# Attention on one core: the products of probabilities and values in four bursts instead of three

**Trace summary.** How to read it: one execution, slowest core, us unless ns; L and a number is a source line. 1 busy time by engine, 2 the same in 40 slices (tenths; PEclk the granted TensorE clock), 3 DMA queues, 4 the chain that set the end, 5 groups by cost and what they waited for, 6 DMA issues and landing times. The chain is left out here.

```text
span 1431.6 us, 32278 instructions
## 1 busy us (share of the span) xinstructions
PE 1352.4 (94%) x10628; PEld 1013.6 (71%) x10628; DVE 975.2 (68%) x1924; ACT 726.6 (51%) x1243; POOL 277.9 (19%) x563
## 2 busy tenths in 40 slices
PE   5979999999899999999988799999999999999998
PEld 4866666666577655666648778888788888878886
DVE  5857888888522788888868757676756656665555
ACT  2323777777622377777762345444444353344444
POOL 4101112322210123333332402010212221000000
PEclk9996999999999599999997799999999999999999
DMA  8993567677376356776733010000000000000000
GB/s 274 369 387 98 146 166 183 177 177 173 102 235 217 85 149 159 176 184 178 177 109 121 1 35 1 1 0 1 1 1 1 1 1 0 1 15 30 15 30 30
DMA packets 103724, 150.57 MB, mean 105 GB/s; under 512 B 44192, under 2 KB 54048, under 8 KB 103392
## 3 DMA queue, kind: packets, MB, share of 16 engines
q1 hardware_dynamic: 102752, 148.71, 36.9%
q0 software_dynamic: 896, 0.92, 0.3%
HBM read 85.62 MB, written 63.44 MB: 104 GB/s over the span
## 5 line engine op out<-in xcount | busy, mean ns | idle before, releaser
L879 DVE TENSOR_REDUCE block_max<-bank 128x4 f32<-128x512 f32 x640 | 408.0, 683 | 95.5 <-PE bank L936 94.7
L853 ACT ACTIVATE attn_probs<-bank 128x512 f32<-128x512 f32 x640 | 348.2, 598 | 188.6 <-PE bank L936 185.9
L1312 PE MATMUL bank<-xt_sb,expert_parts_sb 128*128 128x512 f32 (+1 forms) x1536 | 367.2, 398 | 3.9 <-POOL tail_ones L1450 2.4
L1312 PEld LDWEIGHTS bank<-xt_sb,expert_parts_sb 128*128 128x128 f32 x1536 | 287.5, 189 | 72.0 <-POOL tail_ones L1450 2.5
L943 PE MATMUL bank<-k,q 48*128 48x512 f32 (+3 forms) x1024 | 313.2, 403 | 19.5 <-PEq L277 9.3
L956 PE MATMUL bank<-q,k 49*128 49x512 f32 (+3 forms) x1024 | 301.1, 371 | 2.2 <-DMA q<-q_parts 0.8
L1322 ACT ACTIVATE spare<-bank,ffn_bias 128x512 f32<-128x512 f32 x256 | 175.5, 688 | 214.5 <-PE bank L1312 187.2
L1331 DVE SCALAR_TENSOR_TENSOR spare<-spare,ffn_share 128x512 f32<-128x512 f32 x224 | 167.1, 756 | 117.9 <-ACT spare L1322 117.3
L956 PEld LDWEIGHTS bank<-q,k 49*128 49x128 f32 x1024 | 164.8, 192 | 100.1 <-ACT attn_probs L853 89.0
L936 PE MATMUL bank<-later,pick 64*128 64x128 bf16 (+2 forms) x1280 | 203.9, 244 | 0.0
L943 PEld LDWEIGHTS bank<-k,q 48*128 48x128 f32 x1024 | 171.2, 198 | 40.1 <-DVE block_max L879 23.4
(11 more groups left out here) (136 smaller groups left out, 1483.1 us busy)
## 6 DMA issues: line engine op xcount, KB each, us to landing
k<-k_parts SPq DMA_DIRECT2D x128, 192.0 KB, 3.6
q<-q_parts SPq DMA_DIRECT2D x128, 192.0 KB, 3.8
weighed<-attn_raw SPq DMA_DIRECT2D x64, 256.0 KB, 2.0
q_parts<-qkv_out_parts SPq DMA_DIRECT2D x16, 512.0 KB, 4.7
k_parts<-qkv_out_parts SPq DMA_DIRECT2D x16, 512.0 KB, 4.7
attn_v_rows<-v_rows SPq DMA_DIRECT2D x64, 128.0 KB, 3.5
spare<-weighed SPq DMA_DIRECT2D x32, 256.0 KB, 3.8
q_parts<-conv_out_parts SPq DMA_DIRECT2D x16, 512.0 KB, 2.8
```

The source lines that it names most:

```text
L853: act.activation(probs[r % 2][:, u, :], exp_bank[exp_bank_of(r, u)][:, :], ACT.Exp, scale=SCALE).then_inc(s_exp_read, 1)
L879: dve.tensor_reduce(out, blocks, AX.X, ALU.max).then_inc(s_max_read, 1)
L1312: mm = pe.matmul(self.unit_bank[u % 4][:, :], self.sh.expert_parts[wi][:, k, e, m * P:(m + 1) * P], self.sh.xt[:, xi, k, bass.ds(S * b, S) ...
```

**Starting point.**

| what | value |
| --- | --- |
| time, median of three | 1432.77 us |
| time of the profiled execution | 1433.18 us |
| its span | 1431.6 us |
| TensorE busy | 1352.4 us, 94% |
| VectorE busy | 975.2 us, 68% |
| ScalarE busy | 726.6 us, 51% |
| products of probabilities and values, L985 | 2048 matmuls, 133.3 to 747.2 us |

**Reference program.**

```python
def _causal_attn(q, k, v):
    scale = 1.0 / math.sqrt(q.shape[-1])
    scores = jnp.einsum('bthd,bshd->bhts', q, k) * scale
    scores = jnp.where(mask, scores, -jnp.inf)      # lower triangle
    attn = jax.nn.softmax(scores, axis=-1)
    return jnp.einsum('bhts,bshd->bthd', attn, v)
...
ctx = _causal_attn(q, k, v)
conv_out = conv(ctx) + conv_b
ctx2 = _causal_attn(conv_out, k, v)
out = ctx2 @ out_w.T + out_b
```

**Change tried.** One table changes: after which unit of a step which key tiles are multiplied. Tile 0 moves from unit 2 to unit 1, tiles 1 and 3, which shared a burst after unit 5, become bursts after units 4 and 6, and tile 2 stays after unit 8.

```diff
-WEIGH_AT = {2: (0,), 5: (1, 3), 8: (2,)}
+WEIGH_AT = {1: (0,), 4: (1,), 6: (3,), 8: (2,)}
```

**Outcome.** Slower: a run takes 1.7% more time than it did.

The time rose from 1433.88 us to 1458.62 us, both medians of four runs (1456.39 to 1462.08 after), so by 24.7 us. The ratio is 1.0167, with a 95% interval of 1.0137 to 1.0197. The profiled execution took 1456.39 us, 23.2 us more than that of before. An execution that lies more than 1.5% above the fastest of its kernel is left out of every comparison.

The account below looks back on a forecast made before the run. TensorE was taken to bound the two attentions. From 1432.8 us, 17.4 us for one more burst in 62 groups less 2 us of shorter waits gave 1448 us, range 1439 to 1455, with a 0.86 chance of slower.

Parts of the forecast that it names:

- TensorE as the limit: In both attentions TensorE sets the end: busy 99.19 of 100 us in the first, VectorE 83.16 and ScalarE 73.08.
- The fixed cost of a burst: Each burst in a group costs TensorE 0.28 us whatever its columns; one more burst in 62 groups adds 17.4 us.
- The credit for waits: Maxima's matmuls wait for block_max about 0.24 us a group; shorter gaps spread TensorE's output, giving back about 2 us.
- the sum: For the whole kernel, 1432.8 us plus 17.4 for the added bursts minus 2 for waits gives 1448 us.
- The strongest way to the other side: Burst behind unit 1 saves 0.34 us a group against 0.28 paid, for about 1429 us; chance of faster 0.08.

**Why the direction of the prediction was right and its size too small.**

**The main cause.** Splitting one burst in two adds a turn of TensorE from scores to products and back in each group, and TensorE is the engine that sets the pace of the attention. In the traces a steady group went from 8.24 to 8.55 us with the change, and this makes 17.2 of the 23.2 us between them. With only the split done (tile 0 left where it was) the kernel took 1454.62 us beside 1433.63, 21.0 us more, for the 24.7 of the change. In the trace of that kernel a steady group is 0.32 us longer, 0.12 us in the bursts and 0.19 us in the units of scores, and 17.0 of its 20.8 us lie in the groups behind the first; most of the rest is a slow start of its second attention. The products, the scores and their columns are the same. What the 0.12 and 0.19 us consist of (first weights of a burst, the end of the scores before it, the empty start behind it) is argued, not shown.

The Trainium skill's page "TensorEngine Tiling (Array Packing)", section Tiling Modes, says under Key Properties that "Changing tiling mode (not just tile) drains the TensorE". The trace fits this: the units run on tiles of 48 or 49 rows by 128 columns, the bursts on tiles of 128 rows by 32, and six of the eight changes between them in the group shown after the change have idle time before the first load, such as 0.16 us before the burst of tile 3 at 308.92 us and 0.20 us before the unit behind it. The trace does not separate a drain from other waits there.

**TensorE as the limit.** The prediction took it from 99.19 us of busy time in 100. That held: VectorE and ScalarE had less to do per 100 us after the change, and the time followed TensorE's turns.

**The fixed cost of a burst.** The prediction set two bursts of different length side by side, took off the part that goes by columns, and was left with 0.28 us per burst, 17.4 us in 62 groups. It was the right term, and that its total fits is in part luck: the cost per group was a little small (0.32 us with the split alone, 0.305 us with the whole change), and the count too large, since the steps at the end of an attention, which make no more maxima, pay nothing. The 56 steady gaps took 17.2 us more.

**The credit for waits.** The prediction gave back 2 us, since shorter bursts would spread TensorE's output and shorten the waits of the maxima's matmuls for VectorE. The waits grew instead, from 0.26 to 0.44 us a group. The way from unit 9 through VectorE's read to unit 1 stayed at 1.56 us (before 1.57), so whatever TensorE saved on that way became waiting. In the group as a whole, the move of tile 0 saved next to nothing beside the split (8.55 us for 8.57). Moved alone, without the split, it cost 8.0 us: four units then stand in a row with three banks for the maxima, and the fourth one's maxima load came 0.18 us behind its exponentials' load, about when VectorE's read of the first one ended. So no 2 us came back that a trace could show.

**What the sum left out.** It priced all 62 groups as steady ones at the full clock and put nothing for the start of an attention, and this is the step that failed most: 62 x 0.28 - 2 = 15.4 us stood against 17.2 us in the steady groups, close, but against 24.7 us in all. The missing part is a slow start. With the change, the first attention ran at a granted clock of 0.50 until about 153 us, before it until about 136 us; in the traces the copy of the first group's products came 5.9 us later than before (146.25 for 140.34 us), and the second 11.00 us behind the first, where before it was 8.24. Beyond a steady group's growth that is 8.4 us, of which 2.4 us came back behind the attentions. With the first six groups of each attention left at three bursts and the others changed, the kernel took 15.1 us more than before, which leaves some 6 to 7 us to the start beyond the turns there.

Why the clock stayed low is open, and it does not go by the number of bursts. In the first attention the clock was back at about 137 us with the split alone and at about 135 us with tile 0 behind unit 0, both with four bursts in every group, and at about 141 us with three bursts and only tile 0 moved. With the split alone it was the second attention that started slowly (low for about 44 us, for 34 before), while the change's own second attention was low for only about 31 us. With the four bursts of the change in the first groups alone, one execution took 1443.1 us and stayed low in the first attention as long as with the change, another took 1436.4 us.

**The strongest way to the other side** was that the burst behind unit 1 would let the whole wait go, and the time fall to about 1429 us. It did not: the burst stood behind the wait, and the wait stayed. With tile 0 behind unit 0, ahead of the wait, four bursts took 1435.43 us beside 1433.63, no clear difference, and in 100 us of its trace no wait of the maxima's loads for VectorE was left. Covering the wait gave 0.31 us a group (8.24 us for 8.55), near the 0.34 that the idea had for it, but the burst was on the wrong side, and even ahead of the wait it only paid for the fourth turn.

**What to carry to other kernels.**

On an engine that sets the pace, a finer interleaving has a price per turn that can be read from its trace: set two bursts of different length side by side and subtract the part that goes by columns. Then ask which wait the new place of the work covers: only work that stands ahead of the wait fills it. Price the first and last iterations by themselves: the first can run at another clock than the steady ones that the rows show, and the last may pay nothing.

**What was not expected of the hardware.**

TensorE's granted clock stayed at its lower level (0.50, which is 1.2 GHz of 2.4) while the engine was busy all the time: in the change 10.00 us of each 10 us from 130 to 150 us, with VectorE and ScalarE at about half. How long it stays there differs from one kernel to the next and between the two attentions of one: in the first attention until about 136 us before the change, 153 us with it, 141 us with tile 0 moved alone, and 135 to 137 us with the split alone, with tile 0 behind unit 0 and with the first groups left as they were. The stretch lasted about 51 us in the first attention of the change and 31 us in its second; with the split alone it was 38 and 44 us. The Trainium skill's page "TensorE: Matmul & The Clock Gate", section Part 1, says that "The PE array's clock comes from a 2.4 GHz PLL", gated by how busy the engine has been. The traces show the two levels, and a low one that outlasts 20 us of full busy time by the record; what ended the low stretch in one kernel sooner than in another stays open.
